# Unread products in TensorE's waits, and a moved first value row, around the last two of four graph layers

### What is the reference?

```python
def _L2_gnn_ref(x, adj, weight, a, bias):
    adj = adj.at[jnp.diag_indices(N)].set(1.0)
    h = jnp.einsum('bni,io->bno', x, weight)
    e_src = h @ a[:D, 0]
    e_dst = h @ a[D:, 0]
    e = leaky_relu(e_src[:, :, None] + e_dst[:, None, :], negative_slope=0.2)
    e = adj[None, :, :] * e
    attention = softmax(e, axis=-1)
    return jnp.einsum('bij,bjd->bid', attention, h) + bias

def _L3_gnn_ref(h, adj, W, a):
    Wh = jnp.einsum('bnf,of->bno', h, W)
    e = leaky_relu((Wh @ a[:F_OUT])[:, :, None] + (Wh @ a[F_OUT:])[:, None, :], negative_slope=0.2)
    att = softmax(jnp.where(adj[None, :, :] > 0, e, NEG), axis=-1)
    return elu(jnp.einsum('bij,bjo->bio', att, Wh))

# x: (8, 1024, 64), adj: (1024, 1024)
x = x + _L0_gnn_ref(relu(layernorm(x)), ...)
x = x + _L1_gnn_ref(relu(layernorm(x)), adj, ...)
x = x + _L2_gnn_ref(relu(layernorm(x)), adj, L2_gnn_weight, L2_gnn_a, L2_gnn_bias)
x = x + _L3_gnn_ref(relu(layernorm(x)), adj, L3_gnn_W, L3_gnn_a)
```

### What does the change do?

`keep_busy` takes as many columns as its target has, 512 or 128. At the start of the layer the count of 512-column products is now given per layer: four in the third layer, two in the fourth (it was two in both), followed by one of 128 columns. Two 128-column products stand behind the first transposes, one behind the second, and one between the two halves of the columns. The second transposes come before the first value row, not behind it. Behind the value rows stand three 512-column products, not one.

```diff
--- before.py
+++ after.py
@@ -1311,12 +1311,12 @@
     SPLIT = (0, 2, 4, 6, 7)
     DONE = ((slice(0, 4), 2), (slice(4, 6), 3), (slice(6, NT), 5))
 
-    def __init__(self, nc, ctx, x, hx, mask, pairs, ident, fold, eps, name, weights, prob, pt, banks, parts):
+    def __init__(self, nc, ctx, x, hx, mask, pairs, ident, fold, eps, name, weights, prob, pt, banks, parts, warm):
         sb = lambda n, s: ctx.enter_context(nc.sbuf_tensor(f"{name}_{n}", s, F32))
         sem = lambda n: nc.alloc_semaphore(f"{name}_{n}")
         self.nc, self.x, self.hx, self.mask, self.pairs = nc, x, hx, mask, pairs
         self.ident, self.fold, self.eps, self.weights, self.prob, self.pt = ident, fold, eps, weights, prob, pt
-        self.weighted = weights.bias is not None
+        self.weighted, self.warm = weights.bias is not None, warm
         self.x_t = sb("x_t", [F, N])
         self.w_other, self.early = sb("w_other", [F, F]), sb("early", [P, 1])
         self.w_all, self.w_d = sb("w_all", [F, self.COLS]), sb("w_d", [F, P])
@@ -1383,7 +1383,7 @@
 
         def keep_busy(to, times):
             for _ in range(times):
-                nc.tensor.matmul(to, ident[:], self.pairs[:, 0, halves[0]], start=True, stop=True)
+                nc.tensor.matmul(to, ident[:], self.pairs[:, 0, 0:to.shape[-1]], start=True, stop=True)
 
         def turn_rows(q):
             pe.wait_ge(self.norm.normed, q + 1)
@@ -1403,18 +1403,22 @@
             nc.tensor.matmul(ps_d[:, halves[q]], self.w_d[:], x_t[:, halves[q]], start=True, stop=True)\
                 .then_inc(self.d_made, 1)
 
-        keep_busy(turn[:, halves[0]], 2)
+        keep_busy(turn[:, halves[0]], self.warm)
+        keep_busy(turn[:, 0:P], 1)
         turn_rows(0)
+        keep_busy(turn[:, 0:P], 2)
+        turn_rows(1)
         pe.wait_ge(self.w_ready, 3)
+        keep_busy(turn[:, 0:P], 1)
         pe.wait_ge(self.xt_copied[0], 1)
         value_rows(0, (0,))
-        turn_rows(1)
         columns(0)
+        keep_busy(turn[:, 0:P], 1)
         columns(1)
         pe.wait_ge(self.v_copied, 1)
         value_rows(0, (1, 2, 3))
         value_rows(1, range(TPH, NT))
-        keep_busy(self.ps_out[1], 1)
+        keep_busy(self.ps_out[1], 3)
 
         def turn_tile(i):
             pe.wait_ge(self.exped, i + 1)
@@ -1699,10 +1703,10 @@
         with nc.cleanup_on_exit(), ExitStack() as own:
             banks = [own.enter_context(nc.psum_tensor(f"bank{i}", [P, N], F32)) for i in range(4)]
             at = Attention(nc, own, "l1", banks)
-            edge = lambda name, weights, parts: EdgeLayer(nc, own, x, hx, mask, pairs, ident, fold, eps, name, weights,
-                                                          at.prob, at.pt[0], banks, parts)
-            layer2 = edge("layer2", weights2, ((0, 4), (4, 4)))
-            layer3 = edge("layer3", weights3, ((0, 4), (4, 2), (6, 2)))
+            edge = lambda name, weights, parts, warm: EdgeLayer(nc, own, x, hx, mask, pairs, ident, fold, eps, name, weights,
+                                                          at.prob, at.pt[0], banks, parts, warm)
+            layer2 = edge("layer2", weights2, ((0, 4), (4, 4)), 4)
+            layer3 = edge("layer3", weights3, ((0, 4), (4, 2), (6, 2)), 2)
             layer3.stored = nc.alloc_semaphore("stored")
             layer1(nc, own, x, hx, mask, ident, fold, eps, weights1, at, layer2, layer3, out)
```

### What does the profiler show before the change?

How to read it: one execution, slowest core, us unless ns; L and a number is a source line. 1 busy time by engine, 2 the same in 40 slices (tenths; PEclk the granted TensorE clock), 3 DMA queues, 4 the chain that set the end, 5 groups by cost and what they waited for, 6 DMA issues and landing times.

```text
span 452.0 us, 7793 instructions; the slowest of 8 cores (450.0 to 452.0 us)
## 1 busy us (share of the span) xinstructions
PE 389.2 (86%) x3026; PEld 195.3 (43%) x3026; DVE 314.7 (70%) x575; ACT 304.8 (67%) x471; POOL 164.0 (36%) x140
## 2 busy tenths in 40 slices
PE   6956899889995788999999999999997897688484
PEld 5854333333332343444444444444442463455353
DVE  3688888999947697666666676767523863785593
ACT  3473979999834496675767685858543944785883
POOL 3202688999932254443333342434300001000003
PEclk8867899999996999999999999999999996589688
DMA  5960000000000000000000000000000000000001
GB/s 119 322 75 2 1 1 0 0 1 0 1 1 1 0 1 1 1 1 1 2 1 1 0 2 1 1 1 0 1 2 1 1 1 0 0 1 2 0 2 25
DMA packets 9332, 6.56 MB, mean 15 GB/s; under 512 B 7120, under 2 KB 8272, under 8 KB 9296
## 3 DMA queue, kind: packets, MB, share of 16 engines
q1 hardware_dynamic: 9296, 6.07, 5.8%
HBM read 5.81 MB, written 0.26 MB: 13 GB/s over the span
## 4 chain that ended last, share of the span: by engine, by line
PE 43%; DVE 13%; ACT 6%; issue 5%; DVEq 0%; POOL 0%; ACTq 0%
PE bank L700 10%; PE bank L851 10%; DVE l_prob L645 5%; PE bank L673 5%; PE bank L712 3%; PE bank L1425 3%; PE bank L1440 2%; DVE l_pt L692 2%; PE bank L883 2%; PE bank L868 2%; ACT l_prob L1607 2%; ACT l_prob L1601 1%; ACT l_prob L652 1%; PE bank L1403 1%; DVE l_pt L1500 1%
## 5 line engine op out<-in xcount | busy, mean ns | idle before, releaser
L645 DVE CUSTOM_DVE_ANT_0 l_prob<-bank,mask 128x1024 f32<-128x1024 f32 x72 | 87.8, 1222 | 52.8 <-PE bank L851 52.1
L663 POOL TENSOR_SCALAR l_prob<-l_prob,l_rowinv 128x1024 f32<-128x1024 f32 x64 | 71.7, 1120 | 114.3 <-DVE l_rowinv L659 114.2
L652 ACT ACTIVATE l_prob<-l_prob,l_negmax 128x1024 f32<-128x1024 f32 x72 | 82.9, 1151 | 18.5 <-DVE l_negmax L645 18.5
L160 POOL TENSOR_TENSOR l_r<-l_r,l_ex 128x1024 f32<-128x1024 f32 x32 | 75.8, 2391 | 35.0 <-ACT l_ex L537 34.9
L851 PE MATMUL bank<-y,xt 64*128 64x512 f32 x256 | 71.0, 631 | 1.5 <-DVE y L989 1.0
L685 ACT ACTIVATE l_pt<-bank 128x512 f32<-128x512 f32 x72 | 43.0, 597 | 42.0 <-PE bank L673 41.5
L673 PEld LDWEIGHTS bank<-ident,l_prob 64*128 64x128 f32 x1152 | 46.5, 138 | 53.1 <-issue 45.4
L673 PE MATMUL bank<-ident,l_prob 64*128 64x64 f32 x1152 | 48.8, 224 | 9.3 <-DVE l_pt L692 8.6
L700 PE MATMUL bank<-l_pt,twin 128*64 128x512 f32 x224 | 56.6, 608 | 0.0
L692 DVE COPY l_pt<-bank 128x512 f32<-128x512 f32 x72 | 48.4, 673 | 7.8 <-PE bank L673 7.8
L531 ACT ACTIVATE l_r<-l_zc,l_nagg 128x1024 f32<-128x1024 f32 x32 | 36.6, 1145 | 14.6 <-DVE l_zc L371 14.6
(11 more groups left out here) (286 smaller groups left out, 552.4 us busy)
## 6 DMA issues: line engine op xcount, KB each, us to landing
pairs<-in_adj_dram SPq DMA_DIRECT2D x4, 1024.0 KB, 9.2
l_ww<-in_L_gnn_Wh_dram SPq DMA_DIRECT2D x2, 256.0 KB, 15.2
x<-in_x_dram SPq DMA_DIRECT2D x1, 256.0 KB, 3.1
l_r<-in_L_gnn_H_dram SPq DMA_DIRECT2D x1, 256.0 KB, 4.2
l_wo<-in_L_gnn_W_out_dram SPq DMA_DIRECT2D x1, 256.0 KB, 14.5
out_dram<-x SPq DMA_DIRECT2D x1, 192.0 KB, 2.3
l_w_in<-in_L_gnn_W_dram SPq DMA_DIRECT2D x2, 32.0 KB, 2.8
l_fcw<-in_L_gnn_fcW_dram SPq DMA_DIRECT2D x2, 32.0 KB, 6.4
```

The source lines that it names most:

```text
L160: nc.gpsimd.tensor_tensor(r[s % 4][:], r[s % 4][:], ex[s % 2][:], ALU.add).then_inc(S["t_done"], 1)
L645: self.nc.vector.tensor_tensor_reduce(out=self.prob[i % 4][:], in0=score, in1=mask, scale=-1.0, scalar=3.0e38, op0=ALU.add, op1=ALU.min, a ...
L652: self.nc.scalar.activation(self.prob[i % 4][:], self.prob[i % 4][:], ACT.Exp, bias=self.negmax[:, c], scale=-1.0, accum_out=self.rowsum[: ...
L663: self.nc.gpsimd.tensor_scalar(self.prob[i % 4][:], self.prob[i % 4][:], self.rowinv[:, i % 4:i % 4 + 1], 1.0, ALU.mult, ALU.mult).then_in ...
```

### What were the times without the change?

| | us |
|---|---|
| median of 3 runs | 456.94 (456.37 to 457.49) |
| the profiled execution | 453.75 |
| its span, slowest core (4) | 452.0 |
| PE busy | 389.2 (86%) |
| DVE busy | 314.7 (70%) |
| ACT busy | 304.8 (67%) |

### Faster or slower?

The kernel needs nearly the same time, 0.41% less.

| | before | with the change |
|---|---|---|
| median, 12 runs each | 456.23 us (454.75 to 457.86) | 454.38 us (452.71 to 457.67) |
| ratio | | 0.9959 (95% interval 0.9939 to 0.9979) |
| profiled span, slowest core | 452.0 (core 4) | 452.1 (core 5) |
| granted clock, cores | 0.925 to 0.942 | 0.942 to 0.959 |

The kernel is 0.41% faster: 1.9 us. The two profiled spans are equal because on the slowest core of after the first wide unread products began 1.65 us later, ahead of everything that changed (374.04 against 372.39). From there to the end the slowest core took 452.0 - 372.39 = 79.6 us before and 452.1 - 374.04 = 78.1 us after.

The account below looks back on a forecast made before the run. TensorE was taken to set the pace, its clock more than its work. The terms -2.1 (third seam) + 0.4 (fourth seam) - 1.0 (tiles of both layers) = -2.7 us led to 454.3 us, range 452.9 to 456.4.

Parts of the forecast that it names:

- The direction and the cause: Third-layer seam: filling TensorE's 2.05 us wait with unread products keeps its clock up; faster at chance 0.76.
- The first term: Seam into the third layer: at full clock the column products end near 381.0 us instead of 383.1, 2.1 off.
- The cost in the fourth seam: Clock already up; value row and narrow products now stand behind the second transposes, so columns end 0.4 us later.
- The turned tiles: Probability tiles after the value rows: one to two per layer gain before the clock falls, 0.5 us off each layer.
- The price of a tile: Turning one probability tile, on the chain: 1.11 us at half clock, 0.71 at full clock.
- The other side: Clock falls inside the seam anyway, added narrow products cost double in both seams: 457.9 us; slower at chance 0.05.

### Why was the prediction right, and where its terms were off?

In this part a seam is the time from the end of the scaling of the first half of the rows (VectorE) to the first scores (ScalarE) of a layer, a tile stretch the time from its first to its eighth exponential. Both are medians of the eight cores of one profiled execution, where nothing else is said. A wide product has 512 columns, a narrow one 128, and nobody reads either.

**The direction and the cause were right.** Said was that the kernel would be faster because unread products in TensorE's wait would keep its clock at full speed in the seam into the third layer. The main cause of the measured gain is this: before, TensorE stood idle for 2.05 us ahead of the transposes, and the column products then ran at a granted clock of 0.50, the lower of its two levels (1.2 of 2.4 GHz), and took 3.78 us. With the change the clock stays at 1.00 there on all cores, and the seam went from 6.84 to 4.57 us. That the filled wait is enough for it, one run shows: the kernel before with only two more wide products in that wait had a seam of 4.37 us and took 0.9943 of the time before (interval 0.9907 to 0.9978). The Trainium skill, page "TensorE: Matmul & The Clock Gate", section "HAM oscillation — how this bites in real kernels", says that a long enough wait between bursts of products drops the clock, so that the next burst starts at half rate. The trace before agrees in kind, with 2.05 us idle and then 0.50. But this wait does not decide alone, as the next paragraph shows.

**The first term: 2.1 us forecast, 2.27 measured.** The size was right (by the means of the cores it is 2.03). Behind it stand three parts. The two more wide products alone took 6.84 - 4.37 = 2.47 us off the seam. The second transposes ahead of the first value row took off 0.70 more: without the narrow products the changed kernel had a seam of 3.67. The narrow products gave 0.90 back, to 4.57. What the prediction left out is that the change holds the clock twice over. With two wide products at the start of the third layer, as before, and all else of the change kept, 1.84 us of idle time stood ahead of the transposes, and the clock held on all eight cores all the same (seam 4.57). With that short start and only the moved transposes it fell on seven cores; with the short start and only the narrow products, on two. Each of these is one execution.

**The cost in the fourth seam: 0.4 us forecast, 0.71 measured.** The mechanism was half right. The prediction charged the seam for the value row now standing behind the second transposes, and about 0.25 us for each narrow product. Without the narrow products the seam took 4.25 us, less than the 4.37 before, so the moved value row costs nothing: the column products start 2.28 us after the scaling, against 2.35 before. The narrow products cost 5.08 - 4.25 = 0.83 us, and two of the five make up all of it. The one between the two halves of the columns costs 0.61, as the columns take 2.54 us from start to end with it and 1.93 without; the one ahead of the value row costs 0.22; the other three stand in waits.

**The turned tiles: 0.5 us less in each layer forecast, 0.18 less in the third and 0.03 more in the fourth measured.** This is the step that failed. By the means of the cores it was 0.07 more and 0.44 less: between 0.15 and 0.37 us in all, where 1.0 was forecast. That the clock would stay up for one or two tiles and then fall was right on most cores: on the slowest core it fell after two. The price of a tile was right too. On the slowest core of each kernel, in the third layer, the time from the first to the second exponential went from 2.93 to 2.61 us, from the third to the fourth from 3.39 to 3.00. But the tiles did not come every 2.9 us, as forecast: from the second to the third exponential and from the fourth to the fifth it was 2.13 at either clock, so a faster turned tile is worth nothing there. And the gain was given back: from the fifth to the sixth it went from 3.52 to 4.14. Before, the clock was at half until 11.0 us after the first exponential, with the change from 5.5 to 12.3 us after it, and four products of the sums fell into that end and took 1.97 us instead of 1.13. So the tiles spent 6.8 us at half clock instead of 11.0, and their stretch was only 19.21 us instead of 19.29. One wide product behind the value rows instead of three made the tile stretches 0.19 and 0.24 us longer. The Trainium skill, page "TensorE: Matmul & The Clock Gate", section "Part 4: PE-mode transpose", says that transposes do not count as TensorE activity for the clock in the way that products do. In the stretch 389 to 391 us stand 0.71 us of transposes in 2.00, and then a fall to 0.69; the trace agrees, but can't tell this from the idle time around them.

**The sum.** Forecast were -2.1 + 0.4 - 1.0 = -2.7 us, measured -2.27 + 0.71 - 0.18 + 0.03 = -1.7 by the traces and -1.9 by the times (ratio 0.9959, 0.9939 to 0.9979). That the forecast of 454.3 us meets the median of 454.38 so closely is luck: the forecast gain was 0.8 us too large, and before came out at 456.23 in these rounds, 0.7 below the 456.94 that the forecast started from.

**The other side** that the prediction named, the clock falling inside the seam with unread products paid double, did not happen on any core of the change in the profiled execution. It did happen on two cores of the kernel with the short start, the narrow products and the old place of the second transposes. They took 68.06 us from the first seam to the last exponential against 64.13 before, because the three wide products ran 5.49 us at half clock in front of the first turned tile. Whether the change itself ever does this is open: in the slowest of its 12 timed executions (457.67 us) one core took 455.9 us at a mean granted clock of 0.938, much like those two cores (456.1 and 456.4 us at 0.937), and there is no trace of it.

### What carries over to other kernels?

Look for a wait of TensorE ahead of a chain of products, and at the granted clock behind it: here two unread products of 0.97 us each, put into one wait, took 2.5 us off a seam and 0.6% (0.2 to 0.9) off the whole kernel. Put them where the engine would wait in any case, as three of the five narrow ones do in the fourth layer. Those between products that the next engine waits for are on the path: here they cost 0.83 to 0.90 us a layer, about a third of what the clock gave. Before pricing a faster product, see which of the intervals behind it depend on it at all. Whether the clock holds differs between cores of one execution, so look at all of them, and keep unread products behind the critical ones few, as they block the queue for twice as long when the clock is down.

### What did the runs show of the hardware that was not expected?

- With one and the same program and the same wait of 1.84 us, the clock held in the seam on six cores and fell on two (seam 4.92 or 7.4 us). What set these two apart is not shown.
- The clock also fell while TensorE worked without a pause. With the change it fell on core 4 at 381.7 us, with TensorE busy from 378 to 386 us, and was back at full at 385.2.
- A narrow product between two wide ones took 0.42 us from its start to the next one's, and the wide one ahead of it 1.00: a quarter of the columns for over two fifths of the time. It made the stretch of both 0.61 us longer.
- The time at half clock in the tiles fell from 11.0 to 6.8 us, and the tile stretch by only 0.08 us on the cores compared, because it no longer covered the first tiles but reached four products of the sums that had run at full clock before.
